# Eight graphs through attention: the closing layers of graphs 2 to 6 begun earlier and laid out one product a step, with VectorE's order changed to suit

## The diff under test

From graph 2 to graph 6 the closing part starts in the graph's own slot: the output projection of its first half is at step 19 and the turning of its norm at step 24 (steps from 32 on are those of the next slot). Its hidden and feed-forward products are put at one a step, where they were two a step before. The tables of the edge masks, the transposed rows and the values move to other steps and banks to make room. On VectorE, the residual of the first half moves to the graph's own slot, the second context is taken ahead of the last finish, and the linear part of graph s + 1 comes ahead of a list tile and the low levels of graph s + 2. For graphs 0 to 4 VectorE adds the last norm's bias in `finish` (one addition of 128x512 for each half) where GpSimd did it (one of 128x1024). Lines marked `...` are left out: they hand bank numbers to the functions on ScalarE and TensorE.

```diff
--- before.py
+++ after.py
@@ -51,6 +51,7 @@

 FIRST = 5
 AHEAD = 2
+POOL_BETA = 5
 SORT_BANK = (2, 1)

 L0B, BO = range(2)
@@ -59,25 +60,36 @@

 PROJECTIONS = [(0, 0), (1, 0), (1, 1), (0, 1)]
 FAR_AT = {0: [(0, 0), (1, 1)], 1: [(2, 0)], 2: [(3, 1), (4, 0)], 4: [(5, 1)], 5: [(6, 2)], 6: [(7, 2)]}
+FAR_AT_SPREAD = {1: [(0, 2)], 2: [(1, 2)], 4: [(2, 0)], 6: [(3, 2)], 10: [(4, 2)], 12: [(5, 2)], 13: [(6, 2)], 14: [(7, 2)]}
 FAR_AT_0 = {0: [(0, 0), (1, 1)], 1: [(2, 0)], 2: [(3, 1), (4, 0)], 4: [(5, 1)], 5: [(6, 0)], 6: [(7, 1)]}
 NEAR_0 = [(0, 2), (1, 0), (2, 1), (3, 2), (4, 0), (5, 1), (6, 2), (7, 0)]
-NEAR_AT = {17: [(0, 2)], 23: [(1, 2), (2, 0)], 24: [(3, 2), (4, 0)], 25: [(5, 2)], 31: [(6, 1), (7, 2)]}
+NEAR_AT_2 = {17: [(0, 2)], 23: [(1, 2), (2, 0)], 24: [(3, 2), (4, 0)], 25: [(5, 2)], 31: [(6, 1), (7, 2)]}
+NEAR_AT = {16: [(0, 2)], 18: [(1, 2)], 23: [(2, 2), (3, 0)], 24: [(4, 0)], 26: [(5, 2)], 31: [(6, 1), (7, 2)]}
 NEAR_AT_1 = {17: [(0, 2), (1, 0)], 20: [(2, 2)], 21: [(3, 2)], 23: [(4, 2)], 24: [(5, 2)], 25: [(6, 2)], 31: [(7, 2)]}
 H_AT = {17: (0, 2), 19: (2, 4), 21: (4, 5), 22: (5, 8)}
+H_AT_SPREAD = {18: (0, 2), 21: (2, 5), 22: (5, 8)}
 H_AT_1 = {22: (0, 4), 23: (4, 8)}

-OUTPROJ_AT, EARLY_OUTPROJ_AT = [{4}, {5}], {21}
-NT_AT, EARLY_NT_AT = [{8}, {8}], {25}
-HID_AT = [{9: [(0, 0), (1, 1)], 10: [(2, 0), (3, 1)]}, {13: [(0, 1), (1, 2)], 14: [(2, 1), (3, 2)]}]
+SPREAD = 2
+OUTPROJ_AT = [{36: 0}, {37: 1}]
+NT_AT = [{40: 0}, {40: 1}]
+HID_AT = [{41: [(0, 0), (1, 1)], 42: [(2, 0), (3, 1)]}, {45: [(0, 1), (1, 2)], 46: [(2, 1), (3, 2)]}]
+FFN_AT = [{43: (0, 1), 44: (2, 3)}, {47: (0, 1), 48: (2, 3)}]
+SUM_AT = [{46: 0}, {49: 1}]
+SPREAD_OUTPROJ_AT = [{19: 0}, {36: 1}]
+SPREAD_NT_AT = [{24: 2}, {40: 1}]
+SPREAD_HID_AT = [{32: [(0, 0)], 33: [(1, 1)], 34: [(2, 0)], 35: [(3, 1)]}, {41: [(0, 1)], 42: [(1, 1)], 43: [(2, 1)], 44: [(3, 1)]}]
+SPREAD_FFN_AT = [{37: (0,), 38: (1,), 39: (2,), 40: (3,)}, {45: (0,), 46: (1,), 47: (2,), 48: (3,)}]
+SPREAD_SUM_AT = [{43: 0}, {50: 1}]
+EARLY_OUTPROJ_AT, EARLY_NT_AT, EARLY_SUM_AT = {21: 0}, {25: 0}, {31: 0}
 EARLY_HID_AT = {26: [(0, 1), (1, 2)], 27: [(2, 1), (3, 2)]}
-FFN_AT = [{11: 0, 12: 1}, {15: 0, 16: 1}]
-EARLY_FFN_AT = {28: 0, 29: 1}
-SUM_AT, EARLY_SUM_AT = [{14}, {17}], {31}
+EARLY_FFN_AT = {28: (0, 1), 29: (2, 3)}
 PROJ_AT = {26: [(0, 0)], 27: [(1, 1)], 28: [(2, 2)], 29: [(3, 0)]}
 PROJ_AT_1 = {28: [(0, 0), (1, 1)], 29: [(2, 2), (3, 0)]}
 PROJ_BANK = dict(pair for pairs in PROJ_AT.values() for pair in pairs)
 VALUE_BANK = (1, 2)
 MASK_AT = {4: [(2, 2)], 7: [(2, 3)], 11: [(2, 4)], 12: [(2, 5)], 15: [(2, 6)], 16: [(2, 7)], 18: [(3, 0)], 21: [(3, 1)]}
+MASK_AT_SPREAD = {4: [(2, 2)], 5: [(2, 3)], 6: [(2, 4)], 7: [(2, 5)], 13: [(2, 6)], 14: [(2, 7)], 15: [(3, 0)], 19: [(3, 1)]}
 MASK_AT_1 = {1: [(2, 0)], 2: [(2, 1)], 4: [(2, 2)], 6: [(2, 3)], 7: [(2, 4)], 11: [(2, 5)], 12: [(2, 6)], 15: [(2, 7)], 18: [(3, 0)], 21: [(3, 1)]}
 MASK_AT_0 = {0: [(1, 6)], 1: [(1, 7)], 12: [(2, 0)], 13: [(2, 1)], 15: [(2, 2)], 17: [(2, 3)], 19: [(2, 4)], 20: [(2, 5)], 24: [(2, 6)], 25: [(2, 7)]}
 MASK_AT_FRONT = {-2: {0: [(2, t) for t in range(T)]}, -1: {10: [(2, 0), (2, 1), (2, 2), (2, 3)], 24: [(2, 4), (2, 5)]}}
@@ -106,12 +118,40 @@

 def masks_at(s):

-    return MASK_AT_FRONT.get(s, {}) if s < 0 else (MASK_AT_0, MASK_AT_1, MASK_AT)[min(s, 2)]
+    return MASK_AT_FRONT.get(s, {}) if s < 0 else (MASK_AT_0, MASK_AT_1, MASK_AT, MASK_AT_SPREAD)[min(s, SPREAD + 1)]


 def near_at(f):

-    return ({}, NEAR_AT_1)[f] if f < 2 else NEAR_AT
+    return ({}, NEAR_AT_1, NEAR_AT_2)[f] if f <= SPREAD else NEAR_AT
+
+
+def far_at(g):
+
+    return FAR_AT_SPREAD if g > SPREAD else FAR_AT if g else FAR_AT_0
+
+
+def rows_at(l):
+
+    return H_AT_SPREAD if l > SPREAD + 2 else H_AT_1
+
+
+def turned_rows_at(f, n):
+
+    if f > SPREAD:
+        return ((0, 0), (1, 2)) if n == 17 else ()
+    first = 18 if f else 3
+    return ((n - first, 0),) if n in (first, first + 1) else ()
+
+
+def aggregate_bank(f, h):
+
+    return 2 if f > SPREAD and h == 0 else h
+
+
+def values_at(f):
+
+    return (29, 30) if f > SPREAD else (30, 30)


 def rank_steps(r):
@@ -425,14 +465,14 @@

             return h * D

-        def closing(s, n, late, early):
+        def closing(s, n, late, spread, early):

             pairs = []
-            for h in range(2):
-                if live(s - 1) and not (s == B and h == 0) and n in late[h]:
-                    pairs.append((s - 1, h, late[h]))
-            if s == B - 1 and n in early:
-                pairs.append((s, 0, early))
+            for e in (s - 1, s):
+                for h in range(2):
+                    at = early if e == B - 1 and h == 0 else spread[h] if SPREAD <= e < B - 1 else late[h]
+                    if live(e) and STEPS * (s - e) + n in at:
+                        pairs.append((e, h, at[STEPS * (s - e) + n]))
             return pairs

         def first_maxima(f):
@@ -737,12 +777,12 @@
                         if t == T - 2 and f >= AHEAD:
                             if f + 1 < B:
                                 scatter_lists(f + 1)
-                            beta2(f - 1)
+                            if f - 1 >= POOL_BETA:
+                                beta2(f - 1)
                     if f == 1:
                         send(f, T - 2)
                         send(f, T - 1)
                         scatter_lists(f + 1)
-                        beta2(f - 1)
                     if f:
                         if f + 1 < B:
                             if f == 1:
@@ -1082,7 +1122,10 @@
                         nc.vector.tensor_scalar(y2[:, t, :], ffn(t), nw4[:, 4, t:t + 1], nw4[:, 3, t:t + 1], ALU.mult, ALU.add).then_inc(s_ffn_used, 1)
                     dve.wait_ge(s_ffn_used, sum_taken(p, h))
                     ch.link(nc.vector.tensor_tensor(y2[:, k, :], y2[:, k, :], rows[:, G2:G2 + 1, :].to_broadcast([P, TH, C]), ALU.mult))
-                    dve.wait_ge(s_x1b, p + 1)
+                    if p < POOL_BETA:
+                        ch.link(nc.vector.tensor_tensor(y2[:, k, :], y2[:, k, :], rows[:, B2R:B2R + 1, :].to_broadcast([P, TH, C]), ALU.add))
+                    else:
+                        dve.wait_ge(s_x1b, p - POOL_BETA + 1)
                     nc.vector.tensor_tensor(y2[:, k, :], y2[:, k, :], x1[:, p % 2, k, :], ALU.add).then_inc(s_out_ready, 1)

                 def first_norm(l):
@@ -1326,29 +1369,36 @@
                         make_lists(r)
                     if live(f):
                         pool_tile(f, 4)
+                    spread = SPREAD <= p < B - 1
                     if live(p):
-                        residual(p, (1,) if s == B else (0, 1))
+                        residual(p, (1,) if p >= SPREAD else (0, 1))
                     if live(f):
                         pool_tile(f, 5)
                     if live(r):
                         list_ranks(r)
                     if live(l):
                         list_tile(l, 0)
+                    if spread:
+                        add_input(p, 0)
                     if live(f):
                         pool_tile(f, 6)
                     if live(g):
                         context(g, 0)
+                    if spread:
+                        finish(p, 0)
+                        if live(f):
+                            pool_tile(f, 7)
                     if live(l):
                         first_norm(l)
                         list_tile(l, 1)
                         merge_pair(0)
-                    if live(p) and s < B:
+                    if p < SPREAD:
                         add_input(p, 0)
                     if live(l):
                         list_tile(l, 2)
-                    if live(f):
+                    if live(f) and not spread:
                         pool_tile(f, 7)
-                    if live(p) and s < B:
+                    if p < SPREAD:
                         finish(p, 0)
                     if live(l):
                         list_tile(l, 3)
@@ -1356,12 +1406,12 @@
                         wide_maxima(g, 1)
                     if live(p):
                         add_input(p, 1)
+                    if live(g):
+                        context(g, 1)
                     if live(l):
                         merge_pair(2)
                     if live(p):
                         finish(p, 1)
-                    if live(g):
-                        context(g, 1)

                 setup()
                 prologue()
@@ -1372,18 +1422,19 @@
                         second_slot()
                     else:
                         middle(s)
-                    if s == B - 1:
+                    if live(g) and s >= SPREAD:
                         residual(g, (0,))
-                    if live(l):
+                    if live(l) and s < SPREAD:
                         list_tile(l, 4)
-                    if live(r) and s > 1:
-                        low_levels(r)
                     if live(f):
                         linear(f)
```

(101 more changed lines are left out.)

2 lines of the change are left out of this document (1 added, 1 removed).

## The computation

```python
def _L0_gnn_ref(A, X, W, b):              # per graph: 1024 nodes, 128 channels
    mask = A != 0
    scores = jnp.where(mask, -jnp.arange(N), neg_inf)
    vals, idx = jax.lax.top_k(scores, S)   # the first 25 neighbours of each node
    feats = jnp.where(valid[..., None], x[idx], neg_inf)
    agg = feats.max(axis=2)
    agg = jnp.where((degree <= S)[..., None], jnp.maximum(agg, 0.0), agg)
    return jax.nn.relu(concat([X, agg]) @ W + b)

def _L1_gnn_ref(x, adj, Wqkv, bqkv, Wo, bo, ln1_g, ln1_b, W1, b1, W2, b2, ln2_g, ln2_b):
    allowed = (adj > 0) | (jnp.swapaxes(adj, 1, 2) > 0) | eye
    q, k, v = heads(split(x @ Wqkv.T + bqkv))        # 8 heads of 16
    scores = jnp.where(allowed[:, None], (q * scale) @ k.T, -jnp.inf)
    ctx = jax.nn.softmax(scores) @ v
    x = _layernorm(x + ctx @ Wo.T + bo, ln1_g, ln1_b)
    ff = jax.nn.relu(x @ W1.T + b1) @ W2.T + b2      # hidden width 512
    return _layernorm(x + ff, ln2_g, ln2_b)

# x: 8 x 1024 x 128 float32, adj: 8 x 1024 x 1024 int32
h = jnp.maximum(_layernorm(x), 0.0)
x = x + _L0_gnn_ref(adj, h, L0_gnn_W, L0_gnn_b)
h = jnp.maximum(_layernorm(x), 0.0)
x = x + _L1_gnn_ref(h, adj, ...)
return x
```

## The kernel as it stood

| what | value |
|---|---|
| median of 3 runs | 1245.75 us (1244.27 to 1246.92) |
| the profiled execution's own time | 1241.42 us |
| its span in the profile | 1239.7 us |
| mean granted TensorE clock | 0.955 |
| busy, TensorE matmuls | 1021.9 us (82%) |
| busy, VectorE | 816.6 us (66%) |
| busy, ScalarE | 797.4 us (64%) |
| busy, GpSimd | 733.6 us (59%) |

### Its profile

The page is one execution under the profiler, slowest core; times in us unless marked ns, Lnnn a source line. Parts: engine busy times, 40 slices in busy tenths (PEclk is TensorE's granted clock), DMA queues, the critical chain, the costliest instruction groups (busy, mean ns, idle before and its releaser), DMA issues.

```text
span 1239.7 us, 28227 instructions
## 1 busy us (share of the span) xinstructions
PE 1021.9 (82%) x10526; PEld 379.9 (31%) x10526; DVE 816.6 (66%) x2946; ACT 797.4 (64%) x1014; POOL 733.6 (59%) x741
## 2 busy tenths in 40 slices
PE   0035687788993989999999999999999999989774
PEld 0022331233321423343334333433343334333222
DVE  8866788768888477887787878877265425222424
ACT  1221267677862767788778877887768656865551
POOL 4776677557777777777777777777777620000000
PEclk9996789899997989999999999999999999999996
DMA  6533336426422434353436343532242210000000
GB/s 199 160 68 108 92 105 163 149 56 138 124 82 85 136 85 137 89 137 86 135 95 132 86 137 87 137 85 69 73 73 68 65 52 19 16 6 10 10 1 18
DMA packets 95154, 110.72 MB, mean 89 GB/s; under 512 B 17081, under 2 KB 75969, under 8 KB 94977
## 3 DMA queue, kind: packets, MB, share of 16 engines
q1 hardware_dynamic: 68352, 62.67, 16.7%
q0 software_dynamic: 22816, 44.61, 15.6%
q10 hardware_dynamic: 3808, 1.19, 0.4%
HBM read 91.10 MB, written 12.85 MB: 84 GB/s over the span
## 4 chain that ended last, share of the span: by engine, by line
PE 59%; DVE 12%; ACT 12%; issue 6%; POOL 6%; DMA 4%; DVEq 1%; POOLq 0%; SPq 0%
PE sc L1680 20%; ACT probs L1479 12%; PE cb L1700 11%; PE sc L1684 7%; PE m L1743 4%; PE m L1751 4%; POOL nb_low L693 3%; DMA nb_low<-h_rows,lsorted 2%; PE m L1587 2%; PE m L1610 2%; PE sc L1722 2%; DVE cand L834 1%; PE m L1730 1%; POOL nb_low L715 1%; PE m L1615 1%
## 5 line engine op out<-in xcount | busy, mean ns | idle before, releaser
L1479 ACT ACTIVATE probs<-sc 128x1024 f32<-128x1024 f32 x512 | 496.4, 1022 | 248.1 <-PE sc L1684 241.4
L693 POOL DMA_INDIRECT nb_low<-h_rows,lsorted x474 | 471.4, 995 | 164.9 <-issue 126.5
L1700 PE MATMUL cb<-probs,va 128*17 128x512 f32 x2048 | 271.8, 603 | 3.4 <-ACT probs L1479 3.4
L1680 PE MATMUL sc<-q_near,k_g 32*128 32x512 f32 x1024 | 147.8, 647 | 31.9 <-ACT probs L1479 28.9
L1680 PE MATMUL sc<-q_far,k_g 32*128 32x512 f32 x1024 | 149.8, 655 | 21.5 <-ACT probs L1479 21.0
L1020 DVE TENSOR_REDUCE agg<-nb_low 128x128 f32<-128x1024 f32 (+10 forms) x58 | 96.2, 1659 | 66.4 <-DMA nb_low<-h_rows,lsorted 41.6
L1684 PE MATMUL sc<-barred,negident 32*32 32x512 bf16 x4096 | 112.3, 389 | 0.0
L834 DVE MAX8 cand<-keys 128x8 f16<-128x128 f16 x512 | 105.4, 279 | 2.2
L715 POOL DMA_INDIRECT nb_low<-h_rows,first_lists x80 | 80.9, 1011 | 41.2 <-issue 22.5
L1471 ACT ACTIVATE barred<-m 128x512 bf16<-128x512 f32 x128 | 73.4, 610 | 38.4 <-PE m L1615 38.4
L1684 PEld LDWEIGHTS sc<-barred,negident 32*32 32x32 bf16 x4096 | 35.2, 88 | 198.3 <-issue 198.3
(11 more groups left out here) (179 smaller groups left out, 1390.3 us busy)
## 6 DMA issues: line engine op xcount, KB each, us to landing
adj_t<-in_adj_dram SPq DMA_DIRECT2D x64, 512.0 KB
nb_low<-h_rows,lsorted POOLq DMA_INDIRECT x474
xh<-in_x_dram SPq DMA_DIRECT2D x8, 512.0 KB
h_rows<-xh SPq DMA_DIRECT2D x8, 512.0 KB
hl<-h_rows SPq DMA_DIRECT2D x8, 512.0 KB
x<-in_x_dram SPq DMA_DIRECT2D x16, 256.0 KB
out_dram<-h2T SPq DMA_DIRECT2D x16, 256.0 KB, 2.8
ag<-pooled_rows SPq DMA_DIRECT2D x7, 512.0 KB
```

What stands on the lines that cost most here:

```text
L693: pool.indirect_dma_start(out=dst, out_offset=None, in_=h_rows[0:(f + 1) * (N + 1), :], in_offset=bass.IndirectOffsetOnAxis(ap=lsorted[:, ...
L1479: nc.scalar.activation(probs[:, i % 2, 2 * pair:2 * pair + 2, :], sc[:, 2 * pair:2 * pair + 2, :], ACT.Exp, scale=SCALE).then_inc(s_probs, 1)
L1680: nc.tensor.matmul(sc[:, a, :], k[part, :], q[part, :], start=True, stop=False)
L1700: last = nc.tensor.matmul(cb[a * SPAN:a * SPAN + VW, :], va[:, u % 2, a, kt, :], probs[:, i % 2, a, :], start=(kt == 0), stop=(kt == T - 1))
```

## On the chip

Run time stayed within half a per cent, down by 0.33%.

The changed kernel takes 1241.27 us (median of 12 runs, 1237.47 to 1243.22) against 1245.61 us for the kernel before (median of 13). The ratio is 0.9967, with a 95% interval of 0.9956 to 0.9977: 4 us faster, where 16 us had been forecast. The profiled execution took 1238.29 us by its own time, and its span is 1236.5 us.

A forecast was written before the change was run, and what follows sets the result against it. TensorE sets the pace from slot 2 on, nearly full, with gaps waiting for ScalarE's exponentials. Gains of 11 + 1.5 + 3 + 0.5 = 16 us take 1245.75 to about 1230 us, range 1222 to 1243 us.

The forecast's parts named there:

- The filling of steps: Slots 3 to 6: one product or mask beside nearly every step wins back about 11 of 12.8 us waiting for exponentials.
- Slot 7, 3 us: Slot 7: steps around graph 7's early closing stay empty, keeping 7.4 of 11.4 us of waits; about 3 us come back.
- Slot 2: Slot 2 and the rest of slot 6: about 1.5 us expected back.
- VectorE keeping up: VectorE late at steps 19, 29 and 30 was only the strongest way to a loss; slower by over 0.2%: chance 0.10.
- 5 us a slot for lateness: Slots 2 to 5: 5 us lost in each to late VectorE would turn the gain into a 4 us loss, about 1250 us.
- The bias additions taken off GpSimd: GpSimd's freed additions were to give perhaps 0.5 us early on.

## Review

### Why the prediction was wrong in size

The forecast was a gain of 16 us: the products of the closing part, spread one a step, fill the 1.05 us that TensorE waits for ScalarE in an empty step, and VectorE keeps up. The direction and the range of 1222 to 1243 us held. The gain was 4 us, in the main because VectorE did not keep up.

- **The filling of steps, 11 us in slots 3 to 6: right for TensorE's layout, not for the changed kernel.** Two hidden products in a step take 4.33 us and one takes 3.54 us, as long as an empty step; TensorE's wait for the exponentials fell from 12.8 to 1.0 us between 600 and 1060 us. A step with a product and a mask is not free, it takes 3.88 us. In the changed kernel the four slots together gave only 1.9 us. With the finish of the first half back behind a list tile and the linear part back behind the low levels the four slots took 121.7, 121.9, 121.8 and 120.6 us where the kernel before took 124.2 us each: 10.9 us less.
- **Slot 7, 3 us: nearly right.** The forecast's own figures, 11.4 us of waits less 7.4 us that stay, give 4.0 us and not 3. The slot shrank by 4.0 us, but in part for another reason: its wait for the exponentials went down by 3.1 us; and it has one output projection and one turning less, which now run in slot 6.
- **Slot 2, taken to gain with the rest of slot 6 about 1.5 us: wrong.** It grew by 1.6 us. It holds graph 1's closing part in the old form and already two products of graph 2's, which the forecast counted as moving into gaps. They found room (step 24 still takes 3.55 us), but the moved tables lengthened other steps: step 16 went from 4.33 to 4.83 us with a mask put beside two feed-forward products, and step 29 from 3.55 to 4.37 us with half of the values beside a projection, of which step 30 gave back 0.5 us. Step 19 went from 3.55 to 4.02 us for another reason: a mask tile (1.06 us), the normed rows (0.87 us) and a mask of edges (0.59 us) stood on ScalarE ahead of the exponentials of that step.
- **VectorE keeping up: this is the step that failed, and the main cause.** The forecast named VectorE's lateness only as the way to a loss and left it out of the sum. In slots 3 and 4 the changed kernel lost 7.9 us by it. The cause is one place in VectorE's order, not its load: the finish of the first half was put ahead of a norm and a list tile, so VectorE stood idle for 5.5 us (slot 3) and 6.1 us (slot 4) at step 12, waiting for a sum of TensorE's, and was busy with the list work when TensorE needed it at steps 18 to 20. A pooled tile that was put ahead with the finish waited for its gathered rows as well, 2.4 us in slot 3 and 0.7 us in slot 4. With the finish and this tile back behind the list tile the kernel took 1231.35 us, a ratio of 0.9891 against 0.9967, with the same work on VectorE (826.3 against 826.6 us). The two calls were not moved one by one.
- **What a wait costs.** The forecast set 5 us a slot for lateness and did not say what a wait costs beyond its length. In the changed kernel waits of 1.60 and 2.01 us were each followed by a step in which TensorE ran slower, 5.07 us for 3.54 us and 5.70 us for 4.53 us. With the linear part back behind the low levels TensorE waited nearly as long in these slots in all (5.2 against 5.7 us), in pieces of at most 1.4 us, no step behind them was slow, and the slots took 3.1 us less. Against the two slots with both calls moved back (121.7 and 121.9 us), waits of 5.7 us cost 9.0 us and waits of 5.2 us cost 5.9 us.
- **The linear part ahead of the low levels** brought nothing. With it put back the kernel was 4 to 5 us faster (1236.51 us, 0.9934), and with the finish put back as well it made no difference beyond the intervals (0.9884 against 0.9891).
- **The bias additions taken off GpSimd, priced at 0.5 us: too low.** The 0.5 us stood on no row. With the additions back on GpSimd the kernel took 1245.29 us (1.0011 against 0.9967), so their move is worth 4 us of this change by the medians and 5.5 us by the ratios. GpSimd's addition of 2.37 us stood ahead of gathers that VectorE waits for, and VectorE, already late, handed the delay on to TensorE. That price holds for this order; with VectorE on time it was not tried.

The slots add up: 4.0 + 3.6 + 2.4 us gained in slots 7, 6 and 5, 1.6 + 2.3 + 1.8 us lost in slots 2, 3 and 4, a net gain of 4.3 us; slots 0 and 1, the start and the tail, which hold the rest, differ by about 1 us in the profiled pair, for a span 3.2 us shorter.

### What to carry to other kernels

When an engine with a fixed order gets a call whose input comes from another engine, look at what stands behind it: if it reaches the call early, everything behind waits too, and its average load of 67% says nothing about it. Place such a call behind work that needs nothing, just late enough for its own deadline; here that, with the pooled tile behind the call, was worth twice the whole gain of the change. An idle stretch on one engine and a late answer six steps on can be one fact, and the timeline of the engine that was waited for shows it.

### What was unexpected of the hardware

TensorE's clock fell after short waits. In slot 3 it had been at full clock (1.00 in the row from 645 to 653 us), stood still for 1.60 us and was then granted a mean of 0.82 from 653 to 661 us; eight value products took 1.91 us there and 1.05 us at full clock. After the wait of 2.01 us in slot 4 eight score products took 2.09 instead of 1.14 us, a ratio near that of the two levels, 2.4 and 1.2 GHz:

```profile
791.12 1.01 PE L1647 MATMUL m<-identf,ag 128*128 128x128 f32 x4 [2.01 <-DVE h2T L1122]
792.05 2.09 PE L1740 MATMUL sc<-q_far,k_g 32*128 32x512 f32 x8
```

After waits of 1.37 us (with the linear part put back) and of 1.05 us (the empty steps of slot 7) the next step ran at its usual length, and the clock stayed at 1.00. Busy transfers alone do not bring the clock down: with the linear part put back, where TensorE did not wait in this stretch, the DMA share from 653 to 661 us was 0.94, against 0.96 in the changed kernel, and the clock 1.00. The Trainium skill, "TensorE: Matmul & The Clock Gate", Part 1: The HAM clock gate, says that the gate knows only two ratios, half and full; the 0.82 is then a mean over both, and the two lengths of the same products agree with that.
